# Packing routed rows of a mixture of experts in 32 full tiles, with tiles shared by two experts merged by row limits

### Which function is being tuned?

```python
normed = _rmsnorm(x, norm_weight)
probs = jax.nn.softmax(jnp.einsum('bsd,ed->bse', normed, router_weight), axis=-1)
topk_w, topk_idx = jax.lax.top_k(probs, 2)
topk_w = topk_w / jnp.sum(topk_w, axis=-1, keepdims=True)
combine = jnp.sum(jax.nn.one_hot(topk_idx, 8) * topk_w[..., None], axis=-2)
for e in range(8):
    gu = jnp.einsum('bsd,hd->bsh', normed, gate_up_weight[e])
    gate, up = (gu[..., :352], gu[..., 352:])
    hidden = jax.nn.silu(gate) * up
    out_e = jnp.einsum('bsh,dh->bsd', hidden, down_weight[e])
    moe_out = moe_out + combine[..., e, None] * out_e
return x + alpha * moe_out
```

### Which lines change?

The pairs are packed without padding in NP = 32 tiles, so that a tile can hold the end of one expert's rows and the start of the next one's. The work list still has NT = 39 items, each one tile with one expert; a tile that two experts share is in it twice. Gathers, transposes and scatters are now done once per tile (32), the products and the copies of weights once per item (39). The results stay in SBUF in `y_all`, which GpSimd first fills with the lowest number. Each item's result is merged there by a minimum with a limit per row and a maximum with what is there: the limit is large and positive (it becomes infinite) in rows of the item's expert and large and negative elsewhere. VectorE therefore reads the item's tile number into a register for `rows` and for `result`. The scatters follow the gathers by LEAD = 16 tiles, and each waits for eight items more than its own number. The steps that aligned each expert to a tile are gone; new ones work out the items and limits.

```diff
-NT = (B * S * 2 + NE * (P - 1)) // P
+NP = 2 * B * S // P
+NT = NP + NE - 1
+LEAD = 16
+LARGEST = 3.4028234663852886e38
...
-        y_sb = wx[:, :, :].rearrange("p t d -> p (t d)")[:, 6 * P:(6 + RY) * P].rearrange("p (k n) -> p k n", k=RY)
+        y_all = ring[:, 0:NP * P].rearrange("p (t n) -> p t n", t=NP)
...
+        turned_rows = banks[:, 0:2, :].rearrange("p b (s n) -> p (b s) n", n=P)
...
+            gp.memset(ring[:, 0:NP * P], -LARGEST).then_inc(y_clear, 1)
...
-            for j in range(NT + RG - 1):
-                if j < NT:
+            for j in range(NP + LEAD):
+                if j < NP:
                     if j >= RG:
                         pool.wait_ge(xgT_psum, j - RG + 1)
                     gp.indirect_dma_start(out=xg[:, j % RG, :], out_offset=None, in_=nm_d,
                                           in_offset=bass.IndirectOffsetOnAxis(ap=src[:, j:j + 1], axis=0)
                                           ).then_inc(xg_in[j % RG], 16)
-                i = j - (RG - 1)
+                i = j - LEAD
                 if i >= 0:
                     if i == 0:
                         pool.wait_ge(dest_ready, 1)
-                    pool.wait_ge(y_sb_ready, i + 1)
+                    pool.wait_ge(y_kept, min(i + NE, NT))
                     gp.indirect_dma_start(out=y_d, out_offset=bass.IndirectOffsetOnAxis(ap=dest[:, i:i + 1], axis=0),
-                                          in_=y_sb[:, i % RY, :], in_offset=None).then_inc(y_out[i % RY], 16)
+                                          in_=y_all[:, i, :], in_offset=None).then_inc(y_out[i % RY], 16)
...
-            count, tiles, first, shift_e, last = (r_e[:, k, :] for k in range(5))
-            start = ends[:, 0:2 * P].rearrange("p (e c) -> p e c", e=NE)[:, :, 0]
-            own.step(v.tensor_tensor(count, ends[:, 1:2 * P + 1].rearrange("p (e c) -> p e c", e=NE)[:, :, 2 * T - 1], start,
-                                     ALU.subtract))
+            floor_e, unaligned, extra, first = (r_e[:, k, :] for k in range(4))
+            count, before = counts[:, 1:NE + 1], counts[:, 0:NE]
+            first_place = ends[:, 0:2 * P].rearrange("p (e c) -> p e c", e=NE)[:, :, 0]
...
-            own.link(v.tensor_scalar(tiles, count, 1.0 / P, (P - 1.0) / P - 0.5 + 0.5 / P, ALU.mult, ALU.add))
-            own.link(v.tensor_scalar(tiles, tiles, ROUND, ROUND, ALU.add, ALU.subtract))
-            own.link(v.tensor_tensor_scan(last, all_ones[:, 0:NE], tiles, 0.0, ALU.mult, ALU.add))
-            own.link(v.tensor_tensor(first, last, tiles, ALU.subtract))
-            own.link(v.scalar_tensor_tensor(shift_e, first, float(P), start, ALU.mult, ALU.subtract))
-            own.link(v.tensor_tensor(place[:, :, :, :].rearrange("p e i k -> p e (i k)"),
-                                     place[:, :, :, :].rearrange("p e i k -> p e (i k)"),
-                                     shift_e.unsqueeze(2).broadcast_to([P, NE, 2 * T]), ALU.add))
...
+            own.link(v.tensor_scalar(floor_e, first_place, 1.0 / P, (1.0 - P) / (2 * P), ALU.mult, ALU.add))
+            own.link(v.tensor_scalar(floor_e, floor_e, ROUND, ROUND, ALU.add, ALU.subtract))
+            own.link(v.scalar_tensor_tensor(unaligned, floor_e, float(P), first_place, ALU.mult, ALU.is_lt))
+
             dve.wait_ge(rows_psum, 1)
-            v.tensor_copy(dest_f[:, :], banks[:, 7, 0:NT]).then_inc(number_ready, 1)
-            dve.wait_ge(number_ready, 1)
-            v.tensor_tensor(dest_f[:, :], dest_f[:, :], banks[:, 7, NT:2 * NT], ALU.add).then_inc(number_ready, 1)
-            dve.wait_ge(number_ready, 2)
-            own.link(v.tensor_scalar(src_f[:, :], dest_f[:, :], 0.5, -P - 0.25, ALU.mult, ALU.add))
-            own.link(v.tensor_scalar(src_f[:, :], src_f[:, :], ROUND, None, ALU.add))
-            v.tensor_scalar(src[:, :], src_f[:, :], ROUND, 0.0, ALU.subtract, ALU.max).then_inc(src_ready, 1)
-            own.link(v.tensor_tensor(tile_cmp, tile_no[:, :].unsqueeze(2).broadcast_to([P, NT + 1, NE]),
-                                     last.unsqueeze(1).broadcast_to([P, NT + 1, NE]), ALU.is_ge))
-            own.link(v.tensor_reduce(tile_e[:, :], tile_cmp, AX.X, ALU.add))
-            v.tensor_scalar(tile_ei[:, :], tile_e[:, :], NE - 1.0, None, ALU.min).then_inc(experts_ready, 1)
-            dve.wait_ge(src_ready, 1)
-            own.link(v.scalar_tensor_tensor(src_f[:, :], dest_f[:, :], 0.0, past_no[:, :], ALU.is_equal, ALU.mult))
-            own.link(v.scalar_tensor_tensor(dest_f[:, :], dest_f[:, :], -2.0 * P, src_f[:, :], ALU.add, ALU.add))
-            v.tensor_copy(dest[:, :], dest_f[:, :]).then_inc(dest_ready, 1)
+            in_columns, in_rows = banks[:, 7, 0:NP], banks[:, 7, NP:2 * NP]
+            own.link(v.tensor_scalar(src_f[:, :], in_columns, 0.5, -0.25, ALU.mult, ALU.add))
+            own.link(v.scalar_tensor_tensor(src_f[:, :], in_rows, 0.5, src_f[:, :], ALU.mult, ALU.add))
+            v.tensor_scalar(src[:, :], src_f[:, :], ROUND, ROUND, ALU.add, ALU.subtract).then_inc(src_ready, 1)
...
+            own.link(v.tensor_tensor_scan(extra, all_ones[:, 0:NE], unaligned, 0.0, ALU.mult, ALU.add))
+            own.link(v.tensor_tensor(first, floor_e, extra, ALU.add))
+            per_item = lambda a: a.unsqueeze(1).broadcast_to([P, NT, NE])
+            own.link(v.tensor_tensor(reached, item_no.unsqueeze(2).broadcast_to([P, NT, NE]), per_item(first), ALU.is_ge))
+            own.step(v.tensor_reduce(item_e[:, :], reached, AX.X, ALU.add))
+            own.link(v.tensor_tensor(by_expert, reached, per_item(unaligned), ALU.mult))
+            v.tensor_scalar(item_ei[:, :], item_e[:, :], 1.0, None, ALU.subtract).then_inc(experts_ready, 1)
+            own.link(v.tensor_reduce(passed[:, :], by_expert, AX.X, ALU.add))
+            own.link(v.tensor_tensor(item_e[:, :], item_no, passed[:, :], ALU.subtract))
+            v.tensor_scalar(item_ti[:, :], item_e[:, :], NP - 1.0, None, ALU.min).then_inc(experts_ready, 1)
+            own.step(v.tensor_copy(dest_f[:, :], in_columns))
+            own.wait()
+            v.tensor_tensor(dest[:, :], dest_f[:, :], in_rows, ALU.add).then_inc(dest_ready, 1)
+            dve.wait_ge(experts_ready, 2)
+
+            def tile_of_item(j):
+                return dve.value_load(item_ti[0:1, j:j + 1], min_val=0, max_val=NP - 1)
+
+            def limits():
+
+                own.step(v.scalar_tensor_tensor(passed[:, :], passed[:, :], -float(P), place_no[:, :], ALU.mult, ALU.add))
+                own.link(v.tensor_tensor(by_expert, reached, per_item(before), ALU.mult))
+                own.link(v.tensor_reduce(low[:, :], by_expert, AX.X, ALU.add))
+                own.link(v.tensor_tensor(by_expert, reached, per_item(count), ALU.mult))
+                own.step(v.tensor_reduce(high[:, :], by_expert, AX.X, ALU.add))
+                own.link(v.tensor_tensor(low[:, :], passed[:, :], low[:, :], ALU.is_ge))
+                own.link(v.tensor_tensor(high[:, :], passed[:, :], high[:, :], ALU.is_lt))
+                own.link(v.scalar_tensor_tensor(limit[:, :], low[:, :], 1.5, high[:, :], ALU.subtract, ALU.add))
+                own.link(v.tensor_scalar(limit[:, :], limit[:, :], LARGEST, 2.0, ALU.mult, ALU.mult))
...
             def rows(j, k, first=False):
 
-                dve.wait_ge(xgT_psum, j + 1)
+                slot = tile_of_item(j) & 7 if j else 0
+                dve.wait_ge(xgT_psum, min(j + 1, NP))
                 if not first:
                     dve.wait_ge(gu_psum, j - 1)
-                v.tensor_scalar(xgT[:, k, :], banks[:, 7 * k, 0:P], normw_sb[:, 0:1], None, ALU.mult).then_inc(xgT_ready, 1)
+                v.tensor_scalar(xgT[:, k, :], turned_rows[:, bass.ds(slot, 1), :].rearrange("p a n -> p (a n)"),
+                                normw_sb[:, 0:1], None, ALU.mult).then_inc(xgT_ready, 1)
 
             def hide(j, k):
 
                 dve.wait_ge(gate_done, j + 1)
-                v.tensor_tensor(hidden[:, k, :], hidden[:, k, :], banks[:, 3 + k, 0:3 * P], ALU.mult).then_inc(hid_ready, 1)
-
-            def result(j, k, slot, sent_rows=None):
-
+                v.tensor_tensor(hidden[:, k, :], hidden[:, k, :], banks[:, 4 + k, 0:3 * P], ALU.mult).then_inc(hid_ready, 1)
+
+            def result(j, k):
+
+                tile = y_all[:, bass.ds(tile_of_item(j), 1), :].rearrange("p a n -> p (a n)")
                 dve.wait_ge(down_psum, j + 1)
-                if sent_rows is not None:
-                    dve.wait_ge(y_out[slot], sent_rows)
-                v.tensor_copy(y_sb[:, slot, :], banks[:, 5 + k, 0:P]).then_inc(y_sb_ready, 1)
+                if j == 0:
+                    dve.wait_ge(y_clear, 1)
+                else:
+                    dve.wait_ge(y_kept, j)
+                v.scalar_tensor_tensor(tile, banks[:, 6 + k, 0:P], limit[:, j:j + 1], tile, ALU.min, ALU.max).then_inc(y_kept, 1)
...
             rows(0, 0, True)
             rows(1, 1, True)
+            limits()
             hide(0, 0)
             rows(2, 0)
```

(131 more changed lines are left out.)

### What does the profiler show before the change?

One profiled execution on the slowest core, in us unless ns is written; L12 is line 12 of the kernel. 1 busy time (PEld: TensorE's weight loads), 2 busy tenths in 40 slices (PEclk: granted clock), 3 DMA queues, 4 the chain that ended last, 5 costly groups with the idle time before them and its releaser, 6 DMA issues.

```text
span 336.4 us, 5512 instructions
## 1 busy us (share of the span) xinstructions
PE 285.3 (85%) x1444; PEld 200.8 (60%) x1444; DVE 255.4 (76%) x703; ACT 194.8 (58%) x562; POOL 232.3 (69%) x331
## 2 busy tenths in 40 slices
PE   7999989599799479998998871279899999898883
PEld 5344534335472365556576650269899988887663
DVE  3756999999999999999999598829755555545205
ACT  1469969710733424665663599657677755665324
POOL 2535099693999999999994335576777777777600
PEclk9999999979959879997997696569999999999998
DMA  7344532420000150010114632221111211213174
GB/s 206 64 140 133 165 110 73 131 64 0 0 1 0 41 130 19 16 32 0 35 31 94 211 166 63 62 54 49 48 55 46 58 47 51 54 51 56 47 251 126
DMA packets 34695, 25.07 MB, mean 75 GB/s; under 512 B 12880, under 2 KB 32336, under 8 KB 34544
## 3 DMA queue, kind: packets, MB, share of 16 engines
q1 hardware_dynamic: 30432, 19.17, 19.6%
q0 software_dynamic: 2592, 5.38, 5.9%
q10 hardware_dynamic: 1648, 0.27, 0.6%
HBM read 15.70 MB, written 9.11 MB: 74 GB/s over the span
## 4 chain that ended last, share of the span: by engine, by line
DVE 37%; PE 15%; POOL 14%; issue 10%; DMA 3%; ACT 2%; DVEq 0%; POOLq 0%; SPq 0%; ACTq 0%
POOL expert_rows L1001 8%; DVE banks L1204 7%; DVE banks L1186 7%; PE banks L1615 7%; POOL us L993 6%; DVE outer L1195 4%; DVE ring L1172 4%; PE banks L1625 3%; PE banks L1667 2%; DVE banks L1150 1%; DVE ring L1145 1%; DVE slots_buf L1326 1%; DVE x_all L1271 1%; DMA gateT<-expert_rows 1%; DVE banks L1128 1%
## 5 line engine op out<-in xcount | busy, mean ns | idle before, releaser
L1547 PE MATMUL banks<-slots_buf,ident 128*128 128x256 f32 (+3 forms) x236 | 57.9, 393 | 9.6 <-POOL slots_buf L109 8.3
L1615 PE MATMUL banks<-states 128*128 128x128 f32 (+1 forms) x468 | 60.8, 281 | 0.0
L1547 PEld LDWEIGHTS banks<-slots_buf,ident 128*128 128x128 f32 x236 | 39.1, 202 | 29.2 <-POOL slots_buf L109 11.6
L1615 PEld LDWEIGHTS banks<-states 128*128 128x128 f32 (+1 forms) x468 | 55.6, 187 | 0.6 <-DVE slots_buf L1357 0.2
L993 POOL DMA_INDIRECT us<-expert_inputs,src x39 | 37.9, 971 | 15.1 <-issue 11.3
L1001 POOL DMA_INDIRECT expert_rows<-wx,dest x39 | 38.4, 985 | 12.7 <-issue 11.3
L1357 DVE TENSOR_TENSOR slots_buf<-slots_buf,banks 128x384 f32<-128x384 f32 x39 | 21.6, 554 | 29.7 <-ACT slots_buf L766 29.7
L1477 PE MATMUL banks<-front 128*128 128x512 f32 x96 | 42.8, 595 | 0.7 <-ACT front L547 0.7
L109 POOL TENSOR_TENSOR slots_buf<-states,qn 128x256 f32<-128x256 f32 x59 | 37.6, 668 | 1.0 <-DVE us L1186 0.9
L766 ACT ACTIVATE slots_buf<-banks 128x384 f32<-128x384 f32 x39 | 19.2, 491 | 32.6 <-PE banks L1615 32.5
L1440 PE MATMUL banks<-slots_buf,ident 128*128 128x448 f32 (+1 forms) x64 | 33.8, 702 | 3.4 <-ACT rn L512 3.4
(11 more groups left out here) (254 smaller groups left out, 570.1 us busy)
## 6 DMA issues: line engine op xcount, KB each, us to landing
qkv_scratch<-qs SPq DMA_DIRECT2D x12, 256.0 KB, 2.3
raw<-qkv_scratch SPq DMA_DIRECT2D x6, 512.0 KB, 3.3
raw<-_ffn_gate_up_weight_dram SPq DMA_DIRECT2D x1, 2816.0 KB, 9.8
x_all<-in_L_attn_x_dram SPq DMA_DIRECT2D x4, 256.0 KB, 4.8
front<-n_L_ffn_down_weight_dram SPq DMA_DIRECT2D x2, 512.0 KB, 5.2
o_scratch<-qs SPq DMA_DIRECT2D x8, 128.0 KB, 1.8
slots_buf<-o_scratch SPq DMA_DIRECT2D x8, 128.0 KB, 2.5
expert_inputs<-qs SPq DMA_DIRECT2D x4, 256.0 KB, 2.3
```

What stands on the lines that cost most here:

```text
L1547: mm(output_rows(n, s), ident[:, :], slot_rows(slots, s, first_row(s)), start=(s == 0), stop=(not last_block and s == SLOTS - 1)).then_inc ...
L1615: ins = mm(banks[0:m, bank, q * P:(q + 1) * P], gu_cur[:, k, at + h0:at + h0 + m], rhs, start=True, stop=True)
```

### What were the times without the change?

| what | value |
|---|---|
| time, median of three | 341.01 us |
| the profiled execution's own time | 338.17 us |
| its span in the profile | 336.4 us |
| TensorE busy, share of the span | 285.3 us, 85% |
| VectorE busy | 255.4 us, 76% |
| ScalarE busy | 194.8 us, 58% |
| GpSimd busy | 232.3 us, 69% |
| gathers (L993), count and mean | 39, 971 ns |
| scatters (L1001), count and mean | 39, 985 ns |
| granted TensorE clock from 226 to 319 us | 1.00 |
| first transpose of gathered rows | 221.44 us |

### What happened to the run time?

Run time went up by 3.0%.

The kernel with the change takes 349.44 us (median of four runs, 348.73 to 350.21) against 340.08 us before on the same chip: 1.030 times the time, 95% interval 1.027 to 1.034. The forecast was 331 us.

A forecast was written before the change was run, and what follows sets the result against it. TensorE was to replace GpSimd as the limit at the loop's end: 8.6 us from the loop, 1.49 and 0.5 us ahead of it, less 0.5 us for limits, 10.1 us less: 331 us, range 326.5 to 336 (8 in 10).

The forecast's parts named there:

- GpSimd sets the pace of the second half: Second half of the expert loop: GpSimd takes 2.57 us per gather and scatter; with 32 each, 82 us, it leaves the chain.
- TensorE then runs 39 items at 2.11 us: Expert loop: TensorE sets the end, last down product at about 306.9 us, its result at 307.9 against 316.52, gaining 8.6 us.
- register loads that stretch VectorE's turn to 2.6 us: Rival in the loop: two loads and a waiting merge per item, 101 us for 39 items, 343 us; slower by over 1%: 0.04.
- The stretch ahead of the loop gives 2.0 us: Before the loop: six alignment steps go, 1.49 us; narrower tables and a shorter way to gather indices give another 0.5 us.
- the limits take back 0.5 us: Before the first hidden tile: nine small VectorE steps are added, of which 0.5 us was counted as not hidden.
- The tail stays: After the last result: one scatter and then the read back, claimed to stay as before.

### Why was the prediction wrong?

**The main cause.** The change slowed the kernel because every item's down product came to wait for VectorE's register loads: from one down product to the next TensorE took 2.72 us in the middle of the loop, and with the loads taken out 2.19 us. Before the change, the transpose of a gathered tile waited only for `rows` (VectorE's scaled copy of a transposed tile) of two tiles earlier, and never stood waiting for it. After it, TensorE's queue holds, in this order, the gate and up products of item j, the transpose of tile j+2, and the down product of item j-1; the transpose waits for `rows` of item j+1, and VectorE makes those only after the hidden product of item j-1 and the merge of item j-2. Between the hidden product and the merge, and between the merge and `rows`, VectorE loads a tile number into a register. So the down product, which needs only the hidden product, waits for two loads, a merge and a scaling as well. ScalarE's copy of the next down weights, and behind it the next but one gate, wait for that down product in turn. This circle takes 5.36 us for two items, 2.68 us per item, where TensorE alone needs about 2.11 us. The loads make up about 1.0 us of the 5.36: the hidden product, merge and `rows` start 0.82 and 0.91 us apart with the loads in between, and 0.47 and 0.26 us with the loads elsewhere. Without this 1.0 us the circle would take 4.36 us, 2.18 us per item, which is the pace that was measured without the loads. (ScalarE's own two loads stand in the same circle, with their follow-up steps from 254.27 to 255.43 us, 1.2 us of the 5.36. The kernel before has them as well, and no run moved them.)

What TensorE's transposes waited for, in the kernel before (226 to 316 us) and in the kernel after (226 to 304 us), in us and times:

```profile
  DMA us<-expert_inputs,src: 9.7, 23
...
  DVE states L1383: 26.0, 41
```

Both halves of this are shown by runs, against 349.44 us for the change and 339 to 340 us without it. With the loads taken out (fixed tile numbers, and limits that keep all rows) the kernel took 330.93 us. The new order alone is therefore cheap: it was kept there, and TensorE was busy for 56.96 of 57 us in the middle of the loop. With the loads kept but issued before the wait for ScalarE's gate it took 334.19 us. With the loads where they were, but the down product put ahead of the transpose in TensorE's queue, it took 339.19 us. So of the 18.5 us that the loads cost in the changed kernel, about 10 need the new order too; the other 8 stay without it. In that last kernel VectorE has no idle time left, which points to its own turn of about 2.3 us as the limit. In the kernel before, which has time to spare on VectorE and waits for GpSimd in its second half, two such loads per tile cost little: 342.42 us.

**GpSimd sets the pace of the second half, and drops out with 32 gathers and scatters.** Right. A gather and a scatter took 2.57 us together before, and items 20 to 30 came at 2.56 us; after the change no transfer is in the circle, GpSimd waited 21.3 us for merges from 226 to 304 us, and without the loads TensorE alone ran the chain.

**TensorE then runs 39 items at 2.11 us and the last down product starts near 306.9 us.** This is the step that failed. The pace was 2.73 us over items 8 to 19, and the last down product started at 325.57 us. The error is in the wait, not in the work: the forecast let TensorE run without waiting, where the circle above holds it. The 2.11 us was read from a kernel whose transposes waited for nothing recent, and was carried over to one whose order in TensorE's queue the diff changes. For the work alone the size was nearly right: with the loads out, the items came at 2.19 us while there were transposes, and the last down product started at 308.22 us. That this kernel took 330.93 us, beside the 331 us that were forecast, is in part luck: it is 8.3 us less than the 339.25 us of before on the same chip, where the forecast was 10.1 us less.

**Against the forecast stood register loads that stretch VectorE's turn to 2.6 us, 343 us in all, with a chance of 4% for a slowing by over 1%.** The object was right; the mechanism, the price and the chance were not. VectorE's turn with the loads is about 2.3 us, as the run with the down product ahead shows, and not 2.6. That is already enough to take back the whole gain (339.19 us against 339.25 before), but not to slow the kernel. The price was worked out wrongly as well: 343 us comes out only if the 101 us are set against the 100 us of 39 tiles at GpSimd's pace, though only the later part of the loop before ran at that pace. At 2.6 us the 38 steps take 98.8 us, 9.6 more than the 89.2 of before, and with the 1.5 us that the forecast gains ahead of the loop this gives 349 us. The measured time is the same because the circle's pace, 2.65 us over the 38 steps, came out near 2.6 us for another reason. What was missed is that idle time of VectorE doesn't help when it lies ahead of the gate and the loads lie behind it. Busy time hides this: the page of the profile gives VectorE 76% before and after, since a load is not counted as busy. Its price could have been estimated ahead, from ScalarE's loads of the expert's number in the kernel before (226 to 316 us, duration min/median/max in ns):

```profile
L750 ACTq FUSED_REGOPS  x106: 46/152/155, 226.1 to 310.8; - x106
L750 ACTq TENSOR_LOAD <-tile_ei x72: 273/278/404, 225.8 to 310.4; - x72
```

The Trainium skill says in "PSUM — Partial Sum Buffer", Engine vs sequencer instructions, that VectorE's and ScalarE's queues are strict first in, first out, and that some instructions run on the sequencer only. By that rule a load holds up what stands behind it in the queue. The trace agrees: ahead of `rows` VectorE is idle for 0.56 us, and not at all when the same loads are issued earlier. What stands ahead of the load is not held up: the load began at 256.0 us, as the hidden product started (256.03), and ran beside it.

**The stretch ahead of the loop gives 2.0 us, the limits take back 0.5 us.** Near in sum in this trace: the first down product started 1.28 us earlier, against 1.5 us forecast. But it is not settled. Two of the other kernels with the same shorter stretch started theirs at 226.08 us (without the loads) and 226.18 us (loads issued earlier), where the kernel before had 226.10. In the first of them the products that place the pairs took 1.89 us at a granted clock of 0.78 (210 to 214 us), where the changed kernel's took 1.11 us at 0.98, so part of the 1.28 us seems to be the clock's. The first transpose of gathered rows came at 218.07 us in place of 220.30 us (the 221.44 us in the table ahead of the change is the second transpose). The nine steps of the limits ran from 220.34 to 223.25 us, and the first hidden product came at once behind them.

**The tail stays.** Nearly: 0.72 us longer from the start of the last down product to the end, 21.80 us against 21.08. With the loads taken out it was 21.11 us.

### What carries over to other kernels?

When a change gives an engine register loads or other steps of its sequencer, ask where in the queue they stand: ahead of a wait they may be nearly free, behind it they are part of every series that passes there. When the diff moves an instruction with a wait in front of another in TensorE's queue, write down the circle of waits through all engines for one item before taking over the old pace. And if dynamic addresses are needed, load them in the iteration's idle time: here that alone turned 1.030 times the time of before into 0.987.

### What did the runs show of the hardware?

A register load on VectorE takes 0.30 us, and it runs beside the operation issued ahead of it. A register step (0.19 us), a check (0.02 us) and the address follow. An operation of 0.35 us ahead (the merge) hides the load but not these, and 0.56 us of idle time are left before `rows`; behind the hidden product, 0.56 us long, it is 0.27 us before the merge. The Trainium skill gives "~600 ns" as the floor of a `tensor_load` in "DMA: Bandwidth & Descriptors", Latency and other measured facts. The load here, from SBUF, took half of that (median 304 ns of 77); the measurement decides.

TensorE's clock fell once in the loop of the changed kernel. While VectorE worked out the weights of the results, TensorE sat idle for 2.75 us, until 240.70 us; then the down product took 1.08 us in place of 0.69, and the twelve gate and up products behind it 2.56 us in place of 1.34. The two stretches around it, in the kernel after (us from the start, length, busy time of the engines, granted clock, DMA share, GB/s):

```profile
235.00:241.00 6.00, 2.75 (x24) 2.42 (x23) 4.68 (x19) 2.83 (x5) 0.94 (x1) 1.00 0.08 23
241.00:246.00 5.00, 5.00 (x33) 5.00 (x32) 1.75 (x5) 1.72 (x4) 0.94 (x1) 0.66 0.04 13
```

A mean of 0.66 with the products at half their speed means that part of the stretch ran at the lower level, 1.2 GHz, and the rest at 2.4 GHz. These products took 1.6 us longer for it; 3.75 us passed from this down product to the next, 1.0 us more than the 2.72 us of the middle of the loop. In the kernel before, TensorE was busy for 4.99 us of the same 6, and the clock stayed at 1.00 in both stretches. But the pause alone does not decide it. With the loads issued earlier TensorE sat idle even longer, 3.00 us until 240.36 us, and the clock did not fall:

```profile
235.00:241.00 6.00, 3.00 (x27) 2.76 (x26) 3.96 (x17) 2.73 (x5) 1.57 (x3) 1.00 0.13 34
241.00:246.00 5.00, 5.00 (x46) 4.88 (x45) 3.19 (x10) 3.23 (x7) 0.91 (x1) 1.00 0.05 13
```

What made the difference between the two is not shown.
